# Graph attention and message passing: edge tiles summed two at a time over 256 nodes in the first pass

### Which function is being tuned?

```python
q = (x @ Wq.T + bq).reshape(N, H, C)
k = (x @ Wk.T + bk).reshape(N, H, C)
v = (x @ Wv.T + bv).reshape(N, H, C)
alpha = jnp.sum(q[dst] * k[src], axis=-1) / np.sqrt(C)
m = jax.ops.segment_max(alpha, dst, num_segments=N)
e = jnp.exp(alpha - m[dst])
z = jax.ops.segment_sum(e, dst, num_segments=N)
a = e / z[dst]
msg = a[:, :, None] * v[src]
out = jax.ops.segment_sum(msg, dst, num_segments=N)
return out.reshape(N, H * C) + x @ Wskip.T + bskip
```

### What does the change do?

The accumulator's add takes 256 columns that begin at the first node of the even tile of a pair. The odd tile's one-hot is made 256 wide against that same node (new numbers `nrel2`, in the place of a bias tile that is no longer read), the even tile's stays 128 wide. TensorE adds the two into one range of PSUM. To make room the rings of one-hots and of relative numbers are shorter.

```diff
-HOTS = 4
+HOTS = 3
+HOT = 6 * P
-RELS = 6
+RELS = 4
...
-                for k in range(QT):
-                    mm = pe.matmul(ps[:, 4 + j % SUMS, k * P:(k + 1) * P], msg0[:, j % 3, k, :], hot_of[:, j % HOTS, k, :], start=True, stop=True)
+                for i in range(2):
+                    to, hot = ps[:, 4 + j % SUMS, 2 * P * i:2 * P * (i + 1)], hot_of[:, j % HOTS, i, :]
+                    pe.matmul(to, msg0[:, j % 3, 2 * i + 1, :], hot[:, P:3 * P], start=True, stop=False, skip_group_check=True)
+                    mm = pe.matmul(to[:, 0:P], msg0[:, j % 3, 2 * i, :], hot[:, 0:P], start=False, stop=True, skip_group_check=True)
                 mm.then_inc(sum_ready, 1)
...
-                one_hots(q, hot_of[:, q % HOTS], q + 1, hot_ready)
+                if q == 0:
+                    act.wait_ge(pair_ready, 2)
+                to = hot_of[:, q % HOTS]
+                for i in range(2):
+                    t = q * QT + 2 * i
+                    nc.scalar.activation(to[:, i, 0:P], iota, ACT.Square, bias=nrel[:, t:t + 1])
+                    op = nc.scalar.activation(to[:, i, P:3 * P], iota2, ACT.Square, bias=nrel2[:, t // 2:t // 2 + 1])
+                op.then_inc(square_ready, 1)
+                act.wait_ge(square_ready, q + 1)
+                nc.scalar.activation(to, to, ACT.Relu, bias=1.0, scale=-1.0).then_inc(hot_ready, 1)
...
+            def paired_numbers():
+                dve.wait_ge(xkv_sb, 2 * XQ)
+                v.tensor_tensor(nrel2[:], base_i[:, 0::2], base_i[:, 1::2], ALU.subtract).then_inc(pair_ready, 1)
+                dve.wait_ge(pair_ready, 1)
+                v.tensor_tensor(nrel2[:], nrel2[:], nrel[:, 1::2], ALU.add).then_inc(pair_ready, 1)
...
-            def add_tile(j, k, base):
-                if k == 0:
+            def add_pair(j, i, base):
+                if i == 0:
                     dve.wait_ge(sum_ready, j + 1)
-                dve.wait_ge(acc_step, adds_before(j + 1) - QT + k)
-                to = acc[:, 1, bass.ds(base[k], P)]
-                v.tensor_tensor(to, to, ps[:, 4 + j % SUMS, k * P:(k + 1) * P], ALU.add).then_inc(acc_step, 1)
+                dve.wait_ge(acc_step, adds_before(j + 1) - 2 + i)
+                to = acc[:, 1, bass.ds(base[2 * i], 2 * P)]
+                v.tensor_tensor(to, to, ps[:, 4 + j % SUMS, 2 * P * i:2 * P * (i + 1)], ALU.add).then_inc(acc_step, 1)
...
-                        add_tile(j, 0, base)
+                        add_pair(j, 0, base)
...
                     if j is not None:
-                        add_tile(j, 1, base)
-                        add_tile(j, 2, base)
+                        add_pair(j, 1, base)
                     if n == 0 and q < NQ:
                         scores(q)
-                    if j is not None:
-                        add_tile(j, 3, base)
```

More of the change, by code:

```diff
@@ L47 @@
 NW = NODE_TILES * P
+NA = NW + P // 2
 TABLE_TILES = -(-N // P)
@@ L63 @@
 BIG = 1e38
-assert NQ % 2 == 0 and H * BT == P and NT * P >= E and 4 * NT <= NW
+assert NQ % 2 == 0 and H * BT == P and NT * P >= E and 4 * NT <= NW and N + 2 * P <= NA
 assert all(0 < e - s <= BQ for s, e in zip(STARTS, STOPS)) and QT * (NQ - 1) < REAL
-K_ID, K_IOTA, K_NEGB, K_LN, K_EPS, K_NEGP = 0, 128, 256, 257, 258, 259
-K_N = 260
+K_ID, K_IOTA, K_NEGB, K_LN, K_EPS, K_NEGP = 0, 128, 384, 385, 386, 387
+K_N = 388
 V_BSKIP, V_BOUT, V_L1W, V_L1B, V_L2W, V_L2B, V_B2, V_B1, V_MB0, V_MB1 = 0, 1, 2, 3, 4, 5, 6, 7, 11, 12
@@ L174, in build @@
         wqkv = sb("wqkv", [P, 3 * D])
-        bqkv = sb("bqkv", [P, 3 * D])
+        bqkv = sb("bqkv", [P, NT // 2])
         xT = sb("xT", [P, NW])
@@ L180, in build @@
         yvec = sb("yvec", [P, NT * 3])
-        acc = sb("acc", [P, 2, NW])
+        acc = sb("acc", [P, 2, NA])
         rows = sb("rows", [P, RING * QT * 2 * D])
-        hots = sb("hots", [P, HOTS * QC])
+        hots = sb("hots", [P, HOTS * HOT])
         qwin = sb("qwin", [P, 4, QT, D])
@@ L221, in build @@
         iota = consts[:, K_IOTA:K_IOTA + P]
+        iota2 = consts[:, K_IOTA:K_IOTA + 2 * P]
         def vec(j, n=1):
@@ L247, in build @@
         xgT = hots[:, 0:2 * QC].rearrange("p (b n) -> p b n", b=2)
-        hot_of = hots[:].rearrange("p (s t e) -> p s t e", s=HOTS, t=QT)
+        hot_of = hots[:].rearrange("p (s i e) -> p s i e", s=HOTS, i=2)
+        nrel2 = bqkv
         hiddens = hotf[:, 0:8 * QC].rearrange("p (b m n) -> p b m n", b=2, m=4)
@@ L294, in build @@
             sem("rel_ready"), sem("r_ready"), sem("r_out"), sem("emb_sq"), sem("emb_ready"), sem("pad_ready"))
-        rel_out, res_ready, row_sum = sem("rel_out"), sem("res_ready"), sem("row_sum")
+        rel_out, pair_ready, res_ready, row_sum = sem("rel_out"), sem("pair_ready"), sem("res_ready"), sem("row_sum")
         yprep, bprep, b2_in, const_ready, rows_ready = sem("yprep"), sem("bprep"), sem("b2_in"), sem("const_ready"), sem("rows_ready")
@@ L356, in adds_before @@
         def adds_before(j):
-            return 1 + QT * j + len([s for s in STARTS[1:] if s < j])
+            return 1 + QT // 2 * j + len([s for s in STARTS[1:] if s < j])
         block = ctx.enter_context(nc.Block())
@@ L366, in _ @@
             sp.dma_start(wqkv[:], a["wqkv"]).then_inc(ld["w"], 16)
-            sp.dma_start(bqkv[:], a["bqkv"].partition_broadcast(P)).then_inc(ld["w"], 16)
+            sp.dma_start(bqkv[:, 0:3 * D], a["bqkv"].partition_broadcast(P)).then_inc(ld["w"], 16)
             for j in range(4):
@@ L1301, in _ @@
                     square_norms()
+                if q == 6:
+                    paired_numbers()
                 if q in (7, 8):
@@ L1534, in layout @@
     c[:, K_ID:K_ID + P] = np.eye(P)
-    c[:, K_IOTA:K_IOTA + P] = np.arange(P)[None]
+    c[:, K_IOTA:K_IOTA + 2 * P] = np.arange(2 * P)[None]
     c[:, K_NEGB] = -(np.arange(P) % NB)
```

### What does the profiler show before the change?

One profiled execution on the slowest core, in us unless ns is written; L12 is line 12 of the kernel. 1 busy time (PEld: TensorE's weight loads), 2 busy tenths in 40 slices (PEclk: granted clock), 3 DMA queues, 4 the chain that ended last, 5 costly groups with the idle time before them and its releaser, 6 DMA issues. The chain is left out here.

```text
span 2698.8 us, 37664 instructions
## 1 busy us (share of the span) xinstructions
PE 1816.5 (67%) x9796; PEld 1391.1 (52%) x9796; DVE 1720.6 (64%) x4918; ACT 1247.4 (46%) x3084; POOL 1564.5 (58%) x1617
## 2 busy tenths in 40 slices
PE   6555545545545645545577888888777888888877
PEld 5344544544544544544454555555445555555656
DVE  4656656656656656655765676667766676767665
ACT  2545545645645645645544444343434343434433
POOL 3665655665665665666103566666666666666663
PEclk8766766765766666666688888889999888999899
DMA  8665555555555555555001111111111111111111
GB/s 260 186 191 152 156 145 152 161 147 154 156 150 150 161 148 152 157 145 163 27 10 40 40 49 48 47 48 48 48 48 48 46 48 48 48 48 47 48 45 48
DMA packets 227074, 270.79 MB, mean 100 GB/s; under 512 B 43549, under 2 KB 173427, under 8 KB 226349
## 3 DMA queue, kind: packets, MB, share of 16 engines
q0 software_dynamic: 64224, 157.52, 21.6%
q1 hardware_dynamic: 158364, 105.38, 13.6%
q10 hardware_dynamic: 4272, 5.48, 0.6%
HBM read 256.06 MB, written 12.15 MB: 99 GB/s over the span
## 5 line engine op out<-in xcount | busy, mean ns | idle before, releaser
L511 POOL DMA_INDIRECT rows<-kv_tab,src_col x790 | 751.4, 951 | 510.9 <-issue 200.1
L529 POOL DMA_INDIRECT rows<-up_tab,src_col x806 | 791.5, 982 | 436.8 <-issue 201.4
L773 PE MATMUL ps<-hotT,rows 128*128 128x128 f32 x3224 | 481.6, 304 | 164.6 <-DVE rows L1498 97.7
L1466 DVE TENSOR_TENSOR acc<-acc,ps 128x256 f32 x806 | 339.4, 421 | 357.9 <-PE ps L773 153.1
L773 PEld LDWEIGHTS ps<-hotT,rows 128*128 128x128 f32 x3224 | 439.2, 214 | 240.7 <-DVE rows L1498 150.2
L591 PE MATMUL ps<-hots,msg 128*128 128x128 f32 x1616 | 335.1, 373 | 65.5 <-issue 32.1
L591 PEld LDWEIGHTS ps<-hots,msg 128*128 128x128 f32 x1616 | 294.6, 273 | 101.1 <-issue 63.4
L619 PE MATMUL ps<-consts,fw 128*1 128x128 f32 x52 | 18.9, 363 | 356.3 <-DVE bw L1203 219.3
L844 ACT ACTIVATE hotT<-consts,nrel 128x128 f32<-128x128 f32 x806 | 254.9, 389 | 7.6 <-remote 6.9
L844 ACT ACTIVATE hots<-consts,nrel 128x128 f32<-128x128 f32 x808 | 255.5, 386 | 3.3 <-PE ps L591 3.3
L1182 DVE TENSOR_TENSOR acc<-acc,ps 128x128 f32 x808 | 227.8, 282 | 42.8 <-DVE acc L1182 4.2
(11 more groups left out here) (180 smaller groups left out, 2761.3 us busy)
## 6 DMA issues: line engine op xcount, KB each, us to landing
qwin<-q_tab SPq DMA_DIRECT2D x544, 64.0 KB
rel<-rel_far SPq DMA_DIRECT2D x101, 256.0 KB
exb<-q_tab SPq DMA_DIRECT2D x264, 64.0 KB
rows<-up_tab,src_col POOLq DMA_INDIRECT x806
rows<-kv_tab,src_col POOLq DMA_INDIRECT x790
weights<-r_far SPq DMA_DIRECT2D x25, 128.0 KB
emb_rows<-weights SPq DMA_DIRECT2D x25, 128.0 KB
xb<-emb_rows SPq DMA_DIRECT2D x66, 48.0 KB
```

Source lines behind the costliest of these rows:

```text
L511: nc.gpsimd.indirect_dma_start(kvr[:, q % RING, k, :], None, kv_tab, bass.IndirectOffsetOnAxis(src_col[:, t:t + 1].bitcast(U32), 0)).then_ ...
L529: nc.gpsimd.indirect_dma_start(upr[:, q % RING, k, :], None, up_tab, bass.IndirectOffsetOnAxis(src_col[:, t:t + 1].bitcast(U32), 0)).then_ ...
L773: mm = pe.matmul(ps[:, 4 + 2 * (q % 2) + k // 2, (2 * (k % 2) + m) * P:(2 * (k % 2) + m + 1) * P], left[:, q % 2, k, :], hot2[:, q % 2, k, ...
L1466: v.tensor_tensor(to, to, ps[:, 4 + 2 * (q % 2) + k // 2, (k % 2) * 256:(k % 2) * 256 + 256] .rearrange("p (m f) -> p m f", m=2), ALU.add) ...
```

### How long did it take before?

| | |
|---|---|
| median of 3 runs | 2697.95 us (2693.45 to 2698.88) |
| the profiled execution: time, span | 2700.67 us, 2698.8 us |
| granted TensorE clock, mean | 0.781 of full speed |
| PE busy | 1816.5 us (67%) |
| DVE busy | 1720.6 us (64%) |
| POOL busy | 1564.5 us (58%) |
| ACT busy | 1247.4 us (46%) |

### What was expected?

No engine is full in the first pass; a loop of POOL's gathers, earlier matmuls and the softmax chain sets the pace. Terms -20 - 5 + 32 + 3 = +10 us gave 2708 us, range 2672 to 2742.

### What happened to the run time?

New time over old: 1.002, so close to no change.

| | before | after |
|---|---|---|
| median of 38 runs each | 2696.44 us | 2702.36 us |
| ratio (95% interval) | | 1.002 (1.0013 to 1.0027) |
| profiled execution's span | 2698.8 us | 2702.4 us |
| granted TensorE clock, mean | 0.781 | 0.801 |
| PE / ACT / DVE / POOL busy | 1816.5 / 1247.4 / 1720.6 / 1564.5 us | 1891.0 / 1332.9 / 1679.4 / 1567.2 us |

The change makes the kernel slower by 0.2%, 5 to 6 us. VectorE is 41 us less busy, TensorE 75 us and ScalarE 86 us more.

The account below looks back on a forecast made before the run.

Parts of the forecast that it names:

- Adds between chain steps return 20 us while gathers run: First pass, two or three slots in each of 26 batches: wider adds save 0.3 us each, about 20 us.
- Longer sums hold up gathers and chain, 32 us: First pass: POOL and softmax chain wait behind longer TensorE matmuls in two or three slots a batch, about 32 us lost.
- The tail returns 5 us: Tail of the first pass, where two groups are added per slot: the wider adds save 5 us.
- Shorter rings 3 us, wider one-hots on ScalarE hidden: First pass: relative-number ring of four groups, not six, delays loads, about 3 us lost; ACT's roughly 0.4 us mostly hidden.
- The way to the other side, 2677 us: First pass: TensorE gets high clock more often, longer matmuls cost little, DVE saving stands; about 2677 us; chance faster 0.37.

### Why was the prediction wrong, and what it had right?

The kernel became slower by 0.2%, 5 to 6 us, where 10 us (0.4%) were forecast. The main cause is that the longer sums on TensorE cost more than VectorE's shorter adds return. Each was measured alone on the kernel before: with only the sums made 256 columns wide it took 1.0071 of its time, some 19 us more; with only two adds of 256 columns for four of 128 it took 0.9949, some 14 us less. Taking the wide sums back out of the changed kernel made it 0.9956 of the kernel before.

The direction was right. The step that failed is that VectorE's saving between chain steps lies on the path while gathers run; the term for the longer sums was mis-sized, and so was the one for the tail.

- *Adds between chain steps return 20 us while gathers run.* This step failed. Two adds in the first 189 groups alone gave a ratio of 0.9987 (0.9973 to 1.0002), 3.5 us and at most 7. The busy time was saved, but VectorE then waited for others: for gathered rows and queries before the score product 130.7 us of 1000 instead of 96.0, for the chain's totals 75.3 instead of 57.8. An idle gap ahead of a chain step says that VectorE is early there, and the 1.22 us gap in the profile before, from which the forecast argued, was one.
- *Longer sums hold up gathers and chain, 32 us.* Right in kind, too large: 19 us (1.0046 to 1.0095, 12 to 25 us). The added length of 0.6 us a group was near the mean that the traces have, 0.50 us (1.67 to 2.17 us; 0.85 at the low clock, 0.3 to 0.4 at the high one). The 65 slots that the forecast charged (2.5 in each of 26 batches) times 0.50 us are 32 us again, so the error is in the slots: that so many of them pay this length in full. The granted clock of the first pass rose from 0.65 to 0.70 when TensorE had more to stream, and with it the queries' matmuls fell from 367 to 339 ns on the profile's page; how much of the time that gave back was not measured by itself. The forecast charged only the engines that wait for the sums. A matmul as large, put behind the signal and read by nobody, cost 10 us (ratio 1.0035, 176 of 202 groups), so about half of the 19 us may come from what stands behind the sums on TensorE. Both numbers have wide intervals, and the split stays open.
- *The tail returns 5 us.* Right in kind, too small: two adds in the last 13 groups alone gave 0.9952 (9 to 16 us). There VectorE does one add after another, so a group costs 1.89 us with four adds and 1.20 us with two. The only price that the forecast had for a group was the difference of busy times, 0.29 us, where the difference between starts, 0.69 us, is what counts; 13 x 0.69 is 9 us. The profiles show 6 to 7 us of it from the last score product to the first output add (36.9 us for 42.8 to 44.2). The span of that run's profile is 12.4 us shorter than that of the kernel before: 5.9 us of it lie there, 3.7 us before the last gather and 2.8 us behind the first output add, where the two kernels do the same work. What made up that rest stays open; moving the buffers by widening the accumulator did not (0.9998).
- *Shorter rings 3 us, wider one-hots on ScalarE hidden.* 1.0006 for the rings alone, no difference that can be measured. ScalarE is 86 us busier, and the changed kernel with narrow sums is as fast as the one with the two adds alone (0.9956 and 0.9949).
- *The way to the other side, 2677 us.* The clock did rise, as it said. But the longer sums cost 19 us all the same, and the VectorE saving did not stand while gathers ran.

Measured alone, the terms are -3.5, -13, +19 and +1.6 us, which makes +4. The forecast's return of 20 us was too large by 16 or 17, which made the forecast too low. Its 32 us for the sums were too large by 13, its 5 us for the tail too small by 8 and its 3 us for the rings too large by 1, which made it too high. That the sum came within 5 us of the result is luck: the errors nearly cancelled.

### What carries over to other kernels?

Moving work from one engine to another pays only where the first is what the others wait for: price each stage by itself, and expect the saving only in the stage where that engine runs without gaps. In a run of operations that each wait for the one before, count the distance between starts, not the busy time. And when work is added to TensorE, count both its later signal and the matmuls that queue behind it, at both clock levels.

### What did the runs show of the hardware?

- More matmul work in the first pass, useful or not, raised its mean granted clock from 0.65 to 0.70 (200 to 1200 us) in each of three kernels: the change, the wide sums alone, and the matmul that nobody reads. In the seven kernels without it the clock was 0.64 to 0.65.
- On VectorE doubling an fp32 add from 128 to 256 columns took it from 282 ns to 415 to 421 ns. In a chain of such adds a group of four takes 1.89 us from start to start, and a group of two wide ones 1.20 us.
- One stall stays unexplained, and is in both kernels. At the head of nearly every batch VectorE's first scan waits for TensorE's transpose long after the trace has that transpose end (`remote` is a release that the profile ties to no instruction of this core). The waits view of the kernel before, 200 to 1200 us:

```profile
DVE fw L1202 <- remote: 123.5, 17, 8.7
```

and of the kernel after:

```profile
DVE fw L1223 <- remote: 117.6, 17, 8.8
```

Some 7 us in each of 17 batches, far more than the change moved. One case of the kernel before, the transpose and then the scan:

```profile
589.19 0.42 PE L616 MATMUL ps<-consts,alpha 128*128 128x128 f32 x1
...
600.90 0.42 DVE L1202 TENSOR_TENSOR_SCAN fw<-masks,ps 128x128 f32<-128x128 f32 x1 [6.23 <-remote]
```

The trace has the transpose's semaphore rise at 600.81, 11 us after the transpose's end. The ends of matmuls are modelled in these records, so whether TensorE or its signal is late cannot be told from them, and no run here took it apart.
